# Side scores of a graph attention loop in units of 1024 keys instead of 512

## What was changed

In the loop a score unit now covers 1024 keys: two matmuls fill two neighbouring banks, and one VectorE instruction adds the mask and takes the maximum over both. Two such double banks go round where four banks did, for the small units too; units ahead of the loop stay as they were. A step has two or three units instead of four or six. They stand after the second score, after the fourth score, and at the end of the step; none stands any longer between the third and the fourth score, or between the value sums and the pair count.

```diff
--- before.py
+++ after.py
@@ -674,7 +674,7 @@
         raw_q = sb("raw_q", [P, 2, 2 * CHUNK])
         mask_q = sb("mask_q", [P, 2, N], BF16)
         masked = sb("masked", [P, 4, CHUNK], BF16)
-        maxima = sb("maxima", [P, HEADS, KC])
+        maxima = sb("maxima", [P, HEADS, KC // 2])
         first_maxima = sb("first_maxima", [P, QT, HEADS, KC])
         row_max = sb("row_max", [P, HEADS])
         spread = sb("spread", [P, HEADS, 98])
@@ -724,7 +724,9 @@
         y_out = sem("y_out")
 
         PAIRS = NT // 2
-        PREP = HEADS + QT * (HEADS * KC + 1) + 2
+        FIRST_PREP = HEADS + QT * (HEADS * KC + 1) + 2
+        WIDE = KC // 2
+        PREP = HEADS + QT * (HEADS * WIDE + 1) + 2
         FINISH = 2
 
 
@@ -739,14 +741,20 @@
         COPIES = 3 * HEADS
         LAST_NORMS = 10
         OUT_BANK, DEN_BANK = 2, 3
-        SIDE_BANKS, SIDES = 4, 4
-        assert (PREP - FINISH) % SIDES == 0 and (PREP + FINISH) % SIDES == 0
+        SIDE_BANKS, SIDES = 4, 2
+        assert PREP % SIDES == 0 and FINISH % SIDES == 0 and FIRST_PREP % (2 * SIDES) == 2
 
         def side_bank(c, j):
 
 
-            first = {0: PREP, NC: FINISH}.get(c, 0) if isinstance(c, int) else 0
-            return bank(SIDE_BANKS + (first + j) % SIDES)
+            if isinstance(c, int) and c == -1:
+                return bank(SIDE_BANKS + (2 + j) % (2 * SIDES))
+            return bank(SIDE_BANKS + 2 * (j % SIDES))
+
+        def wide_bank(c, j):
+
+            first = SIDE_BANKS + 2 * (j % SIDES)
+            return psum[:, first * BANK:(first + 2) * BANK]
 
         def side_order(with_prep, with_finish):
 
@@ -761,15 +769,15 @@
             if with_prep:
                 rest = []
                 for t in range(QT):
-                    for u, (h, kc) in enumerate((h, kc) for h in range(HEADS) for kc in range(KC)):
+                    for u, (h, kc) in enumerate((h, kc) for h in range(HEADS) for kc in range(WIDE)):
                         rest.append(("score", t, h, kc))
-                        if t > 0 and u == 7:
+                        if t > 0 and u == 3:
                             rest.append(("maximum", t - 1))
                 t = 1
                 while rest:
 
-                    busy = {1: 2, DIVIDE_AT[0]: 2, LOGIT_AT: 1, MIX_AT: 2, XR_AT: 1, TURN_AT: 2, NORM_AT: 1}
-                    count = (4 if t % 2 == 0 else 6) - busy.get(t, 0)
+                    busy = {1: 1, DIVIDE_AT[0]: 1, LOGIT_AT: 1, MIX_AT: 1, XR_AT: 1, TURN_AT: 1}
+                    count = (2 if t % 2 == 0 else 3) - busy.get(t, 0)
                     order[t] += rest[:count]
                     rest, t = rest[count:], t + 1
                 assert t < NT
@@ -797,8 +805,8 @@
         def side_base(c):
 
             if isinstance(c, int) and c == 0:
-                return PREP
-            return (PREP - FINISH) + (PREP + FINISH) * c
+                return FIRST_PREP
+            return (FIRST_PREP - FINISH) + (PREP + FINISH) * c
 
         def exp_slot(t):
 
@@ -1047,7 +1055,7 @@
                 def side(item, c, number, dst):
 
 
-                    at_least(pe, side_read, number + 1 - SIDES)
+                    at_least(pe, side_read, number + 1 - (2 * SIDES if item[0] == "first" else SIDES))
                     kind = item[0]
                     if kind == "x":
                         pe.wait_ge(xc_ready, 1 if isinstance(c, int) and c == 0 else NC + c)
@@ -1061,8 +1069,10 @@
                         _, t, h, kc = item
                         if kc == 0 and h == 0 and t == 0:
                             pe.wait_ge(side_read, number)
-                        mm = nc.tensor.matmul(dst, QA[0:96, h, t * P:(t + 1) * P],
-                                              K[0:96, h, kc * CHUNK:(kc + 1) * CHUNK], start=True, stop=True)
+                        for b in range(2):
+                            at = (2 * kc + b) * CHUNK
+                            mm = nc.tensor.matmul(dst[:, b * BANK:(b + 1) * BANK], QA[0:96, h, t * P:(t + 1) * P],
+                                                  K[0:96, h, at:at + CHUNK], start=True, stop=True)
                     if kind == "first":
                         _, t, h, kc = item
                         if t == 0 and h == 0:
@@ -1090,7 +1100,7 @@
                 def sides(items, c, base, j):
                     for item in items:
                         chunk = c - 1 if item[0] in ("logit", "turn") else c + 1
-                        side(item, chunk, base + j, side_bank(c, j))
+                        side(item, chunk, base + j, (wide_bank if item[0] == "score" else side_bank)(c, j))
                         j += 1
                     return j
 
@@ -1144,18 +1154,17 @@
                             continue
                         score(c, t, 0)
                         score(c, t, 1)
-                        j = sides(items[0:2], c, base, j)
+                        j = sides(items[0:1], c, base, j)
                         score(c, t, 2)
-                        j = sides(items[2:3], c, base, j)
                         score(c, t, 3)
+                        j = sides(items[1:2], c, base, j)
                         sum_values(c, t - 1)
-                        j = sides(items[3:5], c, base, j)
 
                         if t % 2 == 1 and t > 1:
                             count_pair(c, (t - 3) // 2)
                         elif t == 1 and with_finish:
                             count_pair(c - 1, PAIRS - 1)
-                        j = sides(items[5:], c, base, j)
+                        j = sides(items[2:], c, base, j)
 
                 j = 0
                 for step in first_order():
@@ -1236,14 +1245,13 @@
                             op0=ALU.add, op1=ALU.subtract).then_inc(side_read, 1)
                     if kind == "score":
                         _, t, h, kc = item
-                        if kc % 2 == 0:
-                            dve.wait_ge(mask_q_ready, 4 * (QT * c + t) + kc // 2 + 1)
-                        at_least(dve, side_read, number - 3)
+                        dve.wait_ge(mask_q_ready, 4 * (QT * c + t) + kc + 1)
+                        at_least(dve, side_read, number - 1)
                         nc.vector.tensor_tensor_reduce(
-                            out=masked[:, j % 4, :], in0=src,
-                            in1=mask_q[:, t % 2, kc * CHUNK:(kc + 1) * CHUNK], scale=1.0, scalar=FLOOR,
+                            out=masked[:, 2 * (j % 2):2 * (j % 2) + 2, :].rearrange("p a n -> p (a n)"), in0=src,
+                            in1=mask_q[:, t % 2, 2 * kc * CHUNK:2 * (kc + 1) * CHUNK], scale=1.0, scalar=FLOOR,
                             op0=ALU.add, op1=ALU.max, accum_out=maxima[:, h, kc:kc + 1]).then_inc(side_read, 1)
-                        if kc == KC - 1 and h == HEADS - 1:
+                        if kc == WIDE - 1 and h == HEADS - 1:
                             row_maxima(number, maxima[:, :, :])
                     if kind == "first":
                         _, t, h, kc = item
@@ -1293,7 +1301,8 @@
 
                 def sides(items, c, base, j):
                     for item in items:
-                        side(item, c - 1 if item[0] in ("logit", "turn") else c + 1, base, j, side_bank(c, j))
+                        side(item, c - 1 if item[0] in ("logit", "turn") else c + 1, base, j,
+                             (wide_bank if item[0] == "score" else side_bank)(c, j))
                         j += 1
                     return j
 
```

## What the kernel has to compute

```python
attn = jnp.einsum('nhc,mhc->hnm', q, k) / np.float32(np.sqrt(C))
mask = adj == 0.0
neg = jnp.where(mask[None], -jnp.inf, attn)
m = jnp.max(neg, axis=-1, keepdims=True)
...
e = jnp.where(mask[None], 0.0, jnp.exp(neg - jnp.where(all_inf, 0.0, m)))
denom = jnp.sum(e, axis=-1, keepdims=True)
alpha = e / jnp.where(denom == 0.0, 1.0, denom)
out = jnp.einsum('hnm,mhc->hnc', alpha, v)
...
beta = jax.nn.sigmoid(jnp.concatenate([out, x_r, out - x_r], axis=-1) @ Wb)
return beta * x_r + (1.0 - beta) * out
```

## Where the time went without the edit

| | before |
|---|---|
| median of 3 runs | 3108.16 us |
| profiled execution, its own time | 3107.27 us |
| profiled execution, its span | 3105.5 us |
| TensorE busy | 2925.1 us (94%) |
| VectorE busy | 2436.1 us (78%) |
| ScalarE busy | 1722.1 us (55%) |
| GpSimd busy | 1455.6 us (47%) |
| TensorE busy in 2500 to 2700 us, in the loop | 193.03 of 200 us |
| VectorE busy in the same stretch | 157.43 of 200 us |
| GpSimd busy in the same stretch | 95.73 of 200 us |

### Its profile

One profiled execution on the slowest core, in us unless ns is written; L12 is line 12 of the kernel. 1 busy time (PEld: TensorE's weight loads), 2 busy tenths in 40 slices (PEclk: granted clock), 3 DMA queues, 4 the chain that ended last, 5 costly groups with the idle time before them and its releaser, 6 DMA issues. The chain is left out here.

```text
span 3105.5 us, 41981 instructions
## 1 busy us (share of the span) xinstructions
PE 2925.1 (94%) x13484; PEld 1817.4 (59%) x13484; DVE 2436.1 (78%) x3676; ACT 1722.1 (55%) x1852; POOL 1455.6 (47%) x822
## 2 busy tenths in 40 slices
PE   8999999999999998989998779999999999999996
PEld 6788777887787776668875434343433333333432
DVE  6888987888888877778987977786868787877821
ACT  5666676666775665666664024544444544544463
POOL 3455555555554433344633214444444445454564
PEclk9999999999999999999998679999999999999998
DMA  9999998999997886779986443332323324232220
GB/s 365 348 349 341 336 344 312 348 336 337 354 345 287 292 308 223 267 266 354 360 323 211 125 138 109 109 110 99 113 98 106 115 84 139 82 128 94 86 72 24
DMA packets 141213, 686.00 MB, mean 221 GB/s; under 512 B 14656, under 2 KB 20160, under 8 KB 75456
## 3 DMA queue, kind: packets, MB, share of 16 engines
q1 hardware_dynamic: 139296, 681.63, 61.5%
q10 hardware_dynamic: 1696, 1.58, 0.1%
HBM read 674.77 MB, written 2.10 MB: 218 GB/s over the span
## 5 line engine op out<-in xcount | busy, mean ns | idle before, releaser
L550 DVE TENSOR_TENSOR adj_lo<-raw,adj_hi 128x2048 fp32r<-128x2048 f32 x512 | 1205.3, 2376 | 242.4 <-ACT adj_hi L370 233.0
L370 ACT ACTIVATE adj_hi<-raw 128x2048 fp32r<-128x2048 f32 x512 | 978.6, 1916 | 493.8 <-DMA raw<-adj_t_dram 345.7
L932 POOL TENSOR_TENSOR E<-E 128x1024 f32<-128x1024 f32 x256 | 603.8, 2379 | 669.7 <-DVE mask_q L1220 555.1
L997 ACT ACTIVATE E<-psum 128x512 f32<-128x512 f32 x1024 | 577.4, 596 | 580.4 <-PE psum L1106 521.4
L1242 DVE CUSTOM_DVE_ANT_0 masked<-psum,mask_q 128x512 bf16<-128x512 f32 x896 | 578.6, 687 | 157.2 <-PE psum L1064 156.6
L450 PE MATMUL psum<-adj_hi,x_hi 128*128 128x512 f32 x2048 | 589.4, 410 | 39.7 <-POOL x_lo L333 21.9
L457 PE MATMUL psum<-adj_lo,x_hi 128*128 128x512 f32 x2048 | 556.7, 394 | 15.7 <-DVE adj_lo L550 15.2
L1106 PE MATMUL psum<-QB,K 98*128 98x512 f32 x1024 | 561.8, 584 | 0.0
L453 PE MATMUL psum<-adj_hi,x_lo 128*128 128x512 f32 x2048 | 558.1, 395 | 1.4 <-issue 1.4
L450 PEld LDWEIGHTS psum<-adj_hi,x_hi 128*128 128x128 f32 x2048 | 387.9, 192 | 150.2 <-issue 35.7
L457 PEld LDWEIGHTS psum<-adj_lo,x_hi 128*128 128x128 f32 x2048 | 386.3, 190 | 107.2 <-DVE adj_lo L550 26.4
(11 more groups left out here) (145 smaller groups left out, 1945.6 us busy)
## 6 DMA issues: line engine op xcount, KB each, us to landing
raw<-adj_t_dram SPq DMA_DIRECT2D x448, 1024.0 KB, 7.1
raw<-adj_dram SPq DMA_DIRECT2D x64, 1024.0 KB, 6.8
raw_q<-adj_dram SPq DMA_DIRECT2D x128, 512.0 KB, 4.5
raw_t<-adj_t_dram SPq DMA_DIRECT2D x128, 512.0 KB, 3.7
K<-E SPq DMA_DIRECT2D x96, 64.0 KB, 2.0
out_dram<-y SPq DMA_DIRECT2D x8, 256.0 KB, 2.5
w_sb<-weights_dram ACTq DMA_DIRECT2D x1, 960.0 KB, 8.5
X<-x_dram SPq DMA_DIRECT2D x1, 256.0 KB, 3.0
```

What stands on the lines that cost most here:

```text
L370: act.activation(adj_hi[:, slot, :], raw[:, slot, :], ACT.Copy, **sums)\
L550: nc.vector.tensor_tensor(adj_lo[:, slot, :], raw[:, slot, :], adj_hi[:, slot, :].bitcast(F32), ALU.subtract)\
L932: pool.tensor_tensor(E[:, q % 2, part_], E[:, q % 2, part_], E[:, 2 + q % 2, part_], ALU.add)\
L997: act.activation(E[:, exp_slot(t), h * CHUNK:(h + 1) * CHUNK], bank(h % 2), ACT.Exp)\
```

## Measured

The kernel now needs 2.2% more time.

| | before | after |
|---|---|---|
| median | 3107.51 us (4 runs) | 3175.9 us (4 runs, 3171.88 to 3178.0) |
| ratio to before | | 1.0224, 95% interval 1.0212 to 1.0236 |
| profiled execution, its own time | 3107.27 us | 3177.67 us |
| profiled execution, its span | 3105.5 us | 3175.9 us |
| loop, from the first exponential of step 0 to that of the last step | 1236.8 us | 1300.6 us |

The change costs 68 us.

The account below looks back on a forecast made before the run. The prediction took TensorE to bound the loop. Its terms, -19 (order) + 28 (count waits) + 7 (last row maximum) + 3 (two slots) = +19 us, were discounted to +12 for overlapping waits: 3120 us, range 3088 to 3148.

Parts of the forecast that it names:

- TensorE as the bottleneck, VectorE's saving off the path: In the loop: TensorE has little idle time, so VectorE's saving of some 30 us falls mostly off the path.
- The order saves 0.19 us in each pair of steps, 19 us in all: Count directly after the value sums: 0.19 us saved in about 98 pairs of steps, 19 us less.
- The count comes too early for GpSimd and VectorE's extra steps delay it, 28 us: Pair count 0.66 us earlier, mask about 0.75 us later: new waits of 3 to 5 us a chunk, 28 us more.
- VectorE's extra work counted only where it divides, mixes and norms: Steps 4, 6, 8, 12 and 16: division, mixing and norm on VectorE delay the count, 3 to 5 us a chunk.
- The last row maximum of a chunk, 7 us: Chunk's end: it follows three wide units instead of two narrow ones; TensorE waits about 1 us more, 7 us.
- Queries in two slots, 3 us: Queries use two slots instead of four: about 0.5 us more a chunk, 3 us.
- The way to the other side: VectorE's 30 us shorten waits at busy steps, additions stay ahead: about 3086 us; faster by over 0.2% had chance 0.33.
- waits that overlap: Discount on the summed terms of the whole kernel, from +19 to +12 us, because waits overlap.

## Looking back

### Why the prediction was wrong

The main cause of the 68 us is where the last unit of an odd step stands to the pair count. In the changed kernel a wide unit stands behind the count. VectorE takes its maximum (1.22 us) ahead of the mask that releases GpSimd, GpSimd's two additions take 4.7 us, and the next count waits for them. Even in a quiet pair of steps (9.24 us) this circle left only 0.18 us, where it had left 1.32 us before, so nearly all extra work of VectorE in this circle becomes a gap of TensorE, and many such gaps are paid again in half clock. With that unit put ahead of the count, and nothing else altered, 2.06 us were left, the kernel took 3127.63 instead of 3175.9 us (ratio to the kernel before 1.0087 instead of 1.0224), and its loop was shorter by 39 of the 64 us that the change had added: by 24 us in steps 5 to 9, 15 in steps 13 and 14, 6 in steps 15 to 18 and 7 in steps 29 to 31, with 12 us given back in the quiet steps. The circle in four kernels, by their traces (us; a pair runs from one count to the next, and those that end in steps 5 and 13 hold VectorE's extra work):

| | count to mask, quiet | left ahead of the next count, quiet | pair ending in step 5 | in step 13 |
|---|---|---|---|---|
| before | 2.76 | 1.32 | 10.09 | 10.99 |
| changed | 3.50 | 0.18 | 10.81 | 11.71 |
| changed, second unit put back between sums and count | 3.52 | 0.58 | 10.85 | 11.75 |
| changed, last unit put ahead of the count | 1.87 | 2.06 | 9.21 | 10.10 |

The steps of the prediction, one by one:

- TensorE as the bottleneck, VectorE's saving off the path: right. VectorE was busy 32 us less (forecast 30), and the kernel became slower.
- The order saves 0.19 us in each pair of steps, 19 us in all: mis-sized. A quiet pair fell from 9.64 to 9.24 us, and the quiet steps gave 27 us. The forecast read only the stretch between sums and count in odd steps. With the last unit put between sums and count a pair took 9.48 us: parting these two costs 0.24 us, near the forecast. With the second unit of every step put behind the sums it took 9.67 us again; what TensorE does in the other 0.2 us was not isolated.
- The count comes too early for GpSimd and VectorE's extra steps delay it, 28 us: right mechanism, near the size. Steps 5 to 9, 13 and 14 rose by 23 us. But one of the two reasons given, that the count was moved forward by 0.66 us, was mis-sized and does not cause the waits. In a quiet pair the slack shrank by 1.14 us: 0.40 because the pair became shorter, 0.74 because the mask came later (2.76 us grown to 3.50, as the forecast's 0.75 us had it). With a unit put back between sums and count the first of these came back, yet the waits stayed (1.68 and 2.24 us) and the kernel took 3198.23 us. Only the mask's delay against the count before it lies inside the circle.
- VectorE's extra work counted only where it divides, mixes and norms, with no term for the row maximum of a query tile: this is the step that failed most. The second tile's last unit moved from step 15 to step 16, so this row maximum now fell behind the mask that releases GpSimd. Its operations on four numbers took 1.19 and 2.27 us, ending with GpSimd's additions, instead of 0.17 us each. TensorE stood 3.2 us, and steps 15 to 18 lost 35 us over the loop. Moving one unit to step 15 took the collision away and 16 us of the loop; a count's wait of 1.98 us came up in its place.
- The last row maximum of a chunk, 7 us: mis-sized by far, steps 29 to 31 lost 26.6 us. TensorE's own wait for it was the 1.0 us forecast. But the gap at the return to the loop's top grew too, from 1.8-2.4 to 2.7-3.3 us, and half clock followed; that the masks of step 30, GpSimd's addition and the count of step 31 hand the delay on was not tested by itself. Part of the 26.6 is work shifted there from earlier steps. Moving two units from step 29 to steps 24 and 26, on top of the one to step 15, gave 12.5 us of the loop back.
- Queries in two slots, 3 us: mis-sized, step 0 lost 6.6 us. With narrow units in four banks, in the new order, it lost nothing.
- Half clock: left out of the sum. The loop had 81.9 us of it instead of 6.8, by estimate some 33 us of the loss; it lies within the groups of steps above. The gaps in steps 5, 13 and 17 of six chunks were 1.85 to 3.2 us long, and half clock went with 13 of these 18.
- The way to the other side, about 3086 us if the additions stay ahead of the count: it was not taken. Wide units did reach 3094.25 us (ratio 0.9972), but only with the last unit ahead of the count and three units moved to other steps.

The sum of 3120 us missed by 56 us. The signs were right. What it missed were the collision behind step 16 (35 us in steps 15 to 18, where it had nothing), the end of the chunk (26.6 us against 7), and the clock, which lies within these and within the waits. With the two slots that makes 45 us between the forecast's sum of 19 and the loop's 64. Another 7 us had been taken off the sum for waits that overlap, which no run bears out, and some 4 us of the 68 lie outside the loop. Narrow units in the new order lost 46 of the 64 us; the other 18 come with wide units and two slots, and how they divide between these two was not isolated.

### What to carry to other kernels

When units are made larger or reordered, follow the circle of waits through all engines and compare its length with TensorE's period, not the slack at one point; work whose result the circle does not need should stand where the other engine is waiting anyway. List also what crosses a fence: small VectorE operations that come to lie behind the release of GpSimd can take as long as GpSimd's instruction (here 2.27 us beside an addition of 2.34). A gap of 2 us in a busy TensorE stretch is to be booked with a chance of half clock: step 13, with its gap of 1.97 us, took 8.3 us in the chunks without it and 9.6 to 9.9 us in those with it.

### What the runs showed of the hardware

Gaps of 1.85 to 3.2 us in a stretch that was otherwise full could bring half clock, and did so for 4 of 6 gaps of 1.85 us, 3 of 6 of 1.97 and 6 of 6 of 3.2; none of the waits of about 1 us in steps 9 and 30 did. The granted clock fell to 0.57 of full speed in the 4 us behind one 1.97 us gap. The stretches at half clock in this loop lasted 3.4 or 6.8 us. A VectorE operation on 128x4 numbers took 2.27 us beside GpSimd's addition and 0.17 us without it, while a row maximum with a single input (128x16 numbers) took 0.17 us beside the same addition. One maximum over two banks took 1.22 us and the next could start 1.14 us after it began, against 0.61 us for each of one bank: doubling the unit saved 0.08 us a pair, no more.
